# Second pass of a two-layer vision block: the feed-forward steps over 1024 tokens at a time

### What does this kernel compute?

```python
EXP_MUL, MAN_MUL = (5, 2)
EXP_ACC, MAN_ACC = (5, 10)
q_mul = lambda x: _float_quantize(x, EXP_MUL, MAN_MUL)
q_acc = lambda x: _float_quantize(x, EXP_ACC, MAN_ACC)

def _qlinear(x, W, b):
    y = q_acc(jnp.einsum('bsk,nk->bsn', q_mul(x), q_mul(W)))
    return q_acc(y + q_mul(b))

def _L1_ffn_ref(x, W1, b1, W2, b2):        # 96 -> 384 -> 96 channels
    h = jax.nn.relu(_qlinear(x, W1, b1))
    y = _qlinear(h, W2, b2)
    return y
```

### What does the change do?

A hidden unit of the second pass becomes one of three blocks over all 1024 tokens, in two neighbouring banks: two matmuls fill it, and one eviction, one bias and one cast work on it. The two pairs of banks, `flipped` and `scores_x`, take turns. Both halves of the mixing share the bank `work[0]`, and both transposes `work[1]`, so each half waits until the one before it is evicted. The lists of TensorE, ScalarE and VectorE are put into another order, and GpSimd forms the root of strip i+2 ahead of both output halves of strip i-1, where it stood between them.

```diff
-        h16s = [t[:, i, :] for t in (h16, h16c) for i in range(4)]
+        h16s = [t[:, 2 * i:2 * i + 2, :] for t in (h16, h16c) for i in range(2)]
+        hidden_pair = [flipped, scores_x]
             # TensorE
             def mix(i, u):
-                if i >= 1:
-                    pe.wait_ge(mixed.sem, mixed.at(i - 1, u + 1))
-                mm(work[u][:, 0:4 * C], simw_t[:, 2 * i + u, :], ...
+                if i + u >= 1:
+                    pe.wait_ge(mixed.sem, mixed.at(i, u))
+                mm(work[0][:, 0:4 * C], simw_t[:, 2 * i + u, :], ...
             def flip_zc(i, u):
-                if i >= 1:
-                    pe.wait_ge(zct_ready.sem, zct_ready.at(i - 1, u + 1))
+                pe.wait_ge(zct_ready.sem, zct_ready.at(i, u))
-                    last = mm(score[u][0:C, j * 128:(j + 1) * 128], ...
+                    last = mm(work[1][0:C, j * 128:(j + 1) * 128], ...
-            def hidden_c(i, h):
-                u, k = h // NK, h % NK
-                pe.wait_ge(zct_ready.sem, zct_ready.at(i, u + 1))
-                before = 2 * NK * i + h - 2
-                if before >= 0:
-                    pe.wait_ge(hc_evac.sem, hc_evac.at(0, before + 1))
-                mm(hidden_bank[h % 2], w1q[1][:, k * 128:(k + 1) * 128], z8ts[i % 2][:, u, :],
-                   start=True, stop=True).then_inc(hc_ready.sem, 1)
+            def hidden_c(i, k):
+                if k == 0:
+                    pe.wait_ge(zct_ready.sem, zct_ready.at(i, 2))
+                if NK * i + k >= 2:
+                    pe.wait_ge(hc_evac.sem, hc_evac.at(i, k - 1))
+                for u in range(2):
+                    last = mm(hidden_pair[(NK * i + k) % 2][:, u, :], w1q[1][:, k * 128:(k + 1) * 128],
+                              z8ts[i % 2][:, u, :], start=True, stop=True)
+                last.then_inc(hc_ready.sem, 1)
             def second_pass():
                 ...
+                hidden_c(0, 0)
+                hidden_c(0, 1)
+                mix(3, 0)
                 for i in range(N):
-                    for h in range(2 * NK):
-                        hidden_c(i, h)
-                        if i == 0 and h == 0:
-                            mix(3, 0)
-                        if h == 1 and i + 3 < N:
-                            mix(i + 3, 1)
-                        if h in (3, 5) and i + 1 < N:
-                            flip_zc(i + 1, h // 5)
-                        if h == 5 and i + 4 < N:
-                            mix(i + 4, 0)
-                        if h in (2, 4) and i >= 1:
-                            output_c(i - 1, h // 4)
+                    hidden_c(i, 2)
+                    if i + 1 < N:
+                        flip_zc(i + 1, 0)
+                    if i + 3 < N:
+                        mix(i + 3, 1)
+                    if i >= 1:
+                        output_c(i - 1, 0)
+                    if i + 1 < N:
+                        flip_zc(i + 1, 1)
+                    if i >= 1:
+                        output_c(i - 1, 1)
+                    if i + 1 < N:
+                        hidden_c(i + 1, 0)
+                        hidden_c(i + 1, 1)
+                    if i + 4 < N:
+                        mix(i + 4, 0)
             # ScalarE
-                run(h16s[at % H16], hidden_bank[h % 2], ACT.Copy).then_inc(hc_evac.sem, 1)
+                run(h16s[at % H16], hidden_pair[at % 2][:, :, :], ACT.Copy).then_inc(hc_evac.sem, 1)
-                run(h8s[i % 2][:, h % NK, h // NK, :], h16s[(2 * NK * i + h) % H16], ACT.Copy, saturate=False
+                run(h8s[i % 2][:, k, :, :], h16s[(NK * i + k) % H16], ACT.Copy, saturate=False
             def second_pass():
                 ...
                 for i in range(N):
-                    for h in range(2 * NK):
-                        hidden_c(i, h)
-                        if h >= 2:
-                            quantise_c(i, h - 2)
-                        elif i >= 1:
-                            quantise_c(i - 1, h + 4)
-                        if h in (3, 5) and i >= 1:
-                            output_c(i - 1, h // 2 - 1)
-                        if h == 4 and i + 1 < N:
-                            store_zc(i + 1, 0)
-                        if h == 0 and i >= 1:
-                            store_zc(i, 1)
+                    hidden_c(i, 0)
+                    if i >= 1:
+                        quantise_c(i - 1, 2)
+                    hidden_c(i, 1)
+                    if i + 1 < N:
+                        store_zc(i + 1, 0)
+                    quantise_c(i, 0)
+                    if i >= 1:
+                        output_c(i - 1, 0)
+                    hidden_c(i, 2)
+                    if i + 1 < N:
+                        store_zc(i + 1, 1)
+                    quantise_c(i, 1)
+                    if i >= 1:
+                        output_c(i - 1, 1)
             # VectorE
             def second_pass():
                 ...
-                for i in range(-1, N):
-                    for h in range(2 * NK):
-                        unit_at = 2 * NK * i + h + NK
-                        if 0 <= unit_at < 2 * NK * N and h < 4:
-                            hidden_c(unit_at // (2 * NK), unit_at % (2 * NK))
-                        if i + 3 < N and h < 2:
-                            mix(i + 3, h)
-                        if i + 3 < N and h in (2, 3):
-                            for t in STATS[h - 2]:
-                                stats_c(i + 3, t)
-                        if unit_at < 2 * NK * N and h == 4:
-                            hidden_c(unit_at // (2 * NK), unit_at % (2 * NK))
-                        if i + 2 < N and h >= 4:
-                            normalise_c(i + 2, h - 4)
-                        if unit_at < 2 * NK * N and h == 5:
-                            hidden_c(unit_at // (2 * NK), unit_at % (2 * NK))
+                mix(2, 0)
+                mix(2, 1)
+                for t in range(TILES):
+                    stats_c(2, t)
+                for u in range(2):
+                    normalise_c(1, u)
+                spreads_c(2)
+                for i in range(N):
+                    hidden_c(i, 0)
+                    for u in range(2):
+                        if i + 3 < N:
+                            mix(i + 3, u)
+                            for t in STATS[u]:
+                                stats_c(i + 3, t)
+                        if u == 0:
+                            hidden_c(i, 1)
+                    for u in range(2):
+                        if i + 2 < N:
+                            normalise_c(i + 2, u)
+                        if u == 0:
+                            hidden_c(i, 2)
                     if i + 3 < N:
                         spreads_c(i + 3)
             # GpSimd
             for i in range(N):
+                if i + 2 < N:
+                    root_of(i + 2)
                 for u in range(2):
                     if i >= 1:
                         output_c(i - 1, u)
-                    if u == 0 and i + 2 < N:
-                        root_of(i + 2)
```

More of the change, by code:

```diff
@@ L409, in build @@
         zct_ready = signal("zct_ready", 2)
[L410 to L413, removed]
+        hc_ready = signal("hc_ready", NK)
+        hc_evac = signal("hc_evac", NK)
+        hc_biased = signal("hc_biased", NK)
+        hc_quant = signal("hc_quant", NK)
         yc_ready = signal("yc_ready", 2)
@@ L1147, in mix @@
                 pe.wait_ge(st_ready.sem, st_ready.at(i // 2, 1))
-                if i >= 1:
-                    pe.wait_ge(mixed.sem, mixed.at(i - 1, u + 1))
+                if i + u >= 1:
+                    pe.wait_ge(mixed.sem, mixed.at(i, u))
                 pe.sem_inc(gate, 1)
-                mm(work[u][:, 0:4 * C], simw_t[:, 2 * i + u, :], mix_w[:, :, :].rearrange("p t c -> p (t c)"),
+                mm(work[0][:, 0:4 * C], simw_t[:, 2 * i + u, :], mix_w[:, :, :].rearrange("p t c -> p (t c)"),
                    start=True, stop=True).then_inc(mix_ready.sem, 1)
@@ L1155, in flip_zc @@
                 pe.wait_ge(zc_ready.sem, zc_ready.at(i, u + 1))
-                if i >= 1:
-                    pe.wait_ge(zct_ready.sem, zct_ready.at(i - 1, u + 1))
+                pe.wait_ge(zct_ready.sem, zct_ready.at(i, u))
                 pe.sem_inc(gate, 1)
                 for j in range(4):
-                    last = mm(score[u][0:C, j * 128:(j + 1) * 128], z8s[i % 2][:, 4 * u + j, :], ident8[:, :],
+                    last = mm(work[1][0:C, j * 128:(j + 1) * 128], z8s[i % 2][:, 4 * u + j, :], ident8[:, :],
                               start=True, stop=True)
                 last.then_inc(zct_flip.sem, 1)
-            def hidden_c(i, h):
-                u, k = h // NK, h % NK
-                pe.wait_ge(zct_ready.sem, zct_ready.at(i, u + 1))
-                before = 2 * NK * i + h - 2
-                if before >= 0:
-                    pe.wait_ge(hc_evac.sem, hc_evac.at(0, before + 1))
+            def hidden_c(i, k):
```

(47 more changed lines are left out.)

### What did one profiled run look like?

The page is one execution under the profiler, slowest core; times in us unless marked ns, Lnnn a source line. Parts: engine busy times, 40 slices in busy tenths (PEclk is TensorE's granted clock), DMA queues, the critical chain, the costliest instruction groups (busy, mean ns, idle before and its releaser), DMA issues.

```text
span 961.2 us, 41716 instructions; the slowest of 8 cores (948.9 to 961.2 us)
## 1 busy us (share of the span) xinstructions
PE 857.9 (89%) x16909; PEld 713.3 (74%) x16909; DVE 720.0 (75%) x2340; ACT 561.9 (58%) x1141; POOL 395.8 (41%) x685
## 2 busy tenths in 40 slices
PE   8689999999999999999999999999978985677665
PEld 7568888888788887888888888888758973344333
DVE  3454778878788787878879778767764895989983
ACT  2333474665646556475664756646353760899996
POOL 4040625356352554525456254530331000366675
PEclk9786999999999999999999999999987995877975
DMA  4362433434344353434424345242244210022211
GB/s 132 61 92 51 88 72 89 110 75 109 70 103 104 67 120 72 102 81 91 113 64 113 81 95 124 39 103 55 69 150 182 68 35 1 13 88 100 101 66 66
DMA packets 112825, 82.01 MB, mean 85 GB/s; under 512 B 88128, under 2 KB 98284, under 8 KB 112636
## 3 DMA queue, kind: packets, MB, share of 16 engines
q1 hardware_dynamic: 112636, 79.34, 34.2%
HBM read 43.13 MB, written 26.21 MB: 72 GB/s over the span
## 4 chain that ended last, share of the span: by engine, by line
PE 74%; DVE 9%; issue 7%; ACT 5%; DMA 2%; SPq 2%; POOL 1%; ACTq 0%; POOLq 0%; DVEq 0%
PE scores_x L820 12%; PE flipped L839 10%; PE pv L865 8%; PE bank L799 8%; PE pv L859 4%; PE bank L761 3%; PE misc L892 3%; PE bank L770 3%; PE flipped L1027 2%; PE bank L802 2%; PE bank L1151 2%; PE flipped L1038 2%; PE bank L750 2%; DMA v_kept<-v_new 1%; PE misc L880 1%
## 5 line engine op out<-in xcount | busy, mean ns | idle before, releaser
L1832 DVE TENSOR_REDUCE maxes<-scores_x 128x6 f32<-128x864 f32 x128 | 134.0, 1047 | 69.2 <-PE scores_x L820 69.1
L820 PE MATMUL scores_x<-keys,queries 64*64 64x144 f32 x3072 | 129.4, 298 | 8.1 <-DVE shifted L1840 4.9
L1398 ACT ACTIVATE probs<-flipped 128x384 f32<-128x384 f32 x128 | 62.2, 486 | 121.7 <-PE flipped L839 121.7
L1840 DVE TENSOR_TENSOR shifted<-scores_x,maxes 128x768 f32<-128x768 f32 x128 | 121.3, 948 | 0.0
L839 PE MATMUL flipped<-ident,shifted 128*128 128x128 f32 x768 | 113.8, 284 | 0.0
L820 PEld LDWEIGHTS scores_x<-keys,queries 64*64 64x64 f32 x3072 | 94.3, 136 | 22.0 <-issue 16.4
L865 PE MATMUL pv<-vmain,probs 128*64 128x17 f32 x3072 | 107.8, 209 | 2.0 <-issue 2.0
L865 PEld LDWEIGHTS pv<-vmain,probs 128*64 128x64 f32 x3072 | 105.8, 139 | 1.7 <-issue 1.7
L802 PE MATMUL bank<-xr,wq 97*32 97x64 f32 x2880 | 103.3, 225 | 0.6 <-issue 0.6
L799 PE MATMUL bank<-xt,wq 97*32 97x64 f32 x2880 | 103.2, 225 | 0.3 <-issue 0.3
L799 PEld LDWEIGHTS bank<-xt,wq 97*32 97x32 f32 x2880 | 87.5, 112 | 14.2 <-issue 12.4
(11 more groups left out here) (287 smaller groups left out, 2035.5 us busy)
## 6 DMA issues: line engine op xcount, KB each, us to landing
vmain<-v_kept SPq DMA_DIRECT2D x96, 102.0 KB, 2.4
v_kept<-v_new SPq DMA_DIRECT2D x16, 430.3 KB
xn_kept<-xn SPq DMA_DIRECT2D x16, 388.0 KB, 3.0
x_tok<-tok_dram SPq DMA_DIRECT2D x16, 384.0 KB, 3.9
x_kept<-x SPq DMA_DIRECT2D x16, 384.0 KB, 3.3
x_new<-x_dram SPq DMA_DIRECT2D x15, 409.2 KB
keys<-kst SPq DMA_DIRECT2D x96, 53.2 KB
queries<-xn_kept SPq DMA_DIRECT2D x13, 388.0 KB, 4.6
```

Of the source, the lines that this page charges most:

```text
L820: last = mm(score[e][64 * j:64 * j + 64, g * NKEY:(g + 1) * NKEY], queries[64 * e:64 * e + 64, par, g, w, :], keys[64 * e:64 * e + 64, g, ...
L1398: run(probs[:, p % 2, 0:NG, :].rearrange("p i n -> p (i n)"), flipped[:, 0, 0:NG * 128], ACT.Exp).then_inc(exp_ready.sem, 1)
L1832: V.tensor_reduce(maxes[:, p % 2, :, :], sc, AX.X, ALU.max).then_inc(max_ready.sem, 1)
L1840: V.tensor_tensor(shifted[:, p % 2, :, :].rearrange("p (e g) k -> p e g k", e=2), sc[:, :, :, 0:MAIN], maxes[:, p % 2, :, :, None].to_broa ...
```

### How fast was the old version?

| | |
|---|---|
| time, median of 3 runs | 966.2 us (964.38 to 968.19) |
| profiled execution's own time | 963.23 us |
| its span on the slowest core | 961.2 us (all cores 948.9 to 961.2) |
| TensorE busy | 857.9 us, 89% |
| VectorE busy | 720.0 us, 75% |
| ScalarE busy | 561.9 us, 58% |
| GpSimd busy | 395.8 us, 41% |

### What happened to the run time?

Change in run time: +1.0%.

The changed kernel takes 977.12 us, the kernel before 965.29 us (medians of 6 runs each, side by side). The ratio is 1.0103, with a 95% interval of 1.0055 to 1.0150; it is lower than that of the two medians because it goes by fast runs alone, without the changed kernel's run of 996.24 us, in which two cores of one die were slow. The change makes the kernel about 1% slower.

The account below looks back on a forecast made before the run. It took ScalarE to carry the second pass, VectorE close behind: 0.6 us over 13 steady strips is 8 us; a 2.5 us late start and 1 us drain leave 4.5 us. Forecast 961.5 us, range 953.5 to 969.

Parts of the forecast that it names:

- The saving on ScalarE: Second pass: wider evictions and casts save ScalarE 0 to 0.12 us for each of six pairs, 0.4 us in a strip.
- The size rule: ScalarE instructions grow by 0.10 us from 384 to 512 columns, so 1024 columns should take 1.00 us, 0.88 behind a neighbour.
- ScalarE carries the loop: Second pass: ScalarE sets the pace, VectorE close behind, so 0.6 us a strip over 13 steady strips is 8 us.
- The new order on TensorE: Steady strips: two hidden pairs go ahead of the mixing matmul, easing ScalarE's 1.02 us stop; gain counted 0.2 us a strip.
- The late start: Pass start: VectorE does strip 1's normalising and strip 2's statistics before the first bias, an estimated 2.5 us late.
- The drain: End of the second pass: the last strip drains in steps twice as long, a loss of about 1 us.
- The earlier root: GpSimd's root, formed earlier in the second pass, ends no wait that the prediction sees and counts nothing.
- The way to the other side: Sole mixing and flip banks make TensorE wait; ScalarE held 0.5 us more every strip gives about 974 us; slower: 0.17.

### Why was the prediction wrong?

The forecast was 961.5 us, slightly faster than before; the kernel became 1% slower. The main cause is two losses in the second pass, sixteen strips of 1024 tokens, which went from 148.3 to 158.6 us. About 8 us arise at its start, where the sole PSUM bank for the mixing holds up strip 0's transposes; a second bank there shortens the pass by 4.0 us. About 4 us arise over the steady strips, where the output matmuls stand behind a mixing that waits for VectorE, and where VectorE, not ScalarE, is now the fullest engine. The end of the pass is about 2 us quicker. With a second mixing bank for the first three strips, the first bias done earlier and the output matmuls put ahead of the mixing matmul, the pass took 148.4 us.

- **The saving on ScalarE, forecast at 0.4 us a strip, was right.** ScalarE's busy time in a strip fell from 7.86 to 7.46 us. With GpSimd's output steps cut to one channel in both kernels, so that ScalarE fills the strip in both, the changed strip took 7.47 us and the old one 7.87 us. The size rule held as well: 1.00 us was estimated for an eviction of 1024 columns, and it took 1.02 to 1.03 us, about 0.90 us to the start of its successor when that stands ready. The Trainium skill, in "ScalarE: Activation LUTs" under "What ACT_TABLE_LOAD costs", gives 0.833 ns a column and an overlap of about 93 ns between back-to-back instructions; the trace agrees, with 0.43 us for 512 more columns and about 0.12 us of overlap.

- **The step that failed: ScalarE carries the loop, so its saving is the strip's.** VectorE was 92% busy with ScalarE at 95%, and the prediction left VectorE's time as it was. It rose from 7.58 to 8.15 us a strip. Even with the output matmuls put ahead of the mixing, so that ScalarE no longer stood still for outputs, it waited 0.72 us a strip for VectorE's biases, and the strip took 8.31 us, as long as before the change. Where VectorE's normalising runs beside GpSimd's two output steps, four tiles mostly take 1.6 to 2.3 us instead of 1.03 us; the new order puts both of a strip's normalisings there. Before, it was mostly the short biases that met GpSimd. With GpSimd's steps cut to one channel the changed kernel's pass became 17.3 us shorter and the old one's 9.0 us. The wide bias in itself is a gain the prediction did not count: alone it takes 0.47 us, against two of 0.34 us. But the normalising takes that back: 36.3 us before, 58.2 us after, over the pass. It is VectorE's side that stretches: GpSimd's steps took 0.91 us as a rule and at most 1.02 us in the changed kernel. The Trainium skill, in "SBUF — State Buffer" under "Who interferes with whom", has VectorE's two-port modes and GpSimd share one pair of ports that the first to issue holds for its whole instruction. The trace agrees, though it does not show which mode an instruction ran in: a bias that started 0.05 us behind a GpSimd step of 0.91 us took 1.15 us instead of 0.47 and ended after it, while an addition and four statistics of VectorE that ran beside GpSimd's steps in the kernel before took 0.54 and 0.73 us, as they do alone.

- **The new order on TensorE, counted as a gain of 0.2 us a strip, was a loss.** The hidden matmuls did get out from behind the mixing of a later strip, where ScalarE used to stop for up to 1.26 us, 0.42 us a strip on average. But the output matmuls got in behind another mixing, which waits until VectorE has emptied the sole bank, and ScalarE stopped for up to 1.98 us, 0.89 us a strip on average. With the output put ahead of that mixing a strip fell from 8.65 to 8.31 us (8.29 before the change) and the pass by 4.8 us. In that run VectorE's biases also stopped meeting GpSimd, so the two effects are not separated.

- **The late start: seen, but with a third of its size.** The prediction gave it 2.5 us, for the first bias behind the normalising. The first cast came 7.9 us later. With a second bank for the first mixings it came 4.9 us earlier and the pass was 4.0 us shorter. With one bank, TensorE's mixing of strip 1's second half waits until VectorE has normalised strip 0 and added strip 1's first half, and strip 0's transposes stand behind that mixing: they started 11.1 us after the first mixing instead of 7.3. All that while the granted clock stayed at 0.50, the lower level, which before the change it left 1.2 to 4.5 us after the first mixing. Doing the first bias ahead of the normalising, on top of the second bank, moved the bias by 2.9 us, close to the 2.5 us of the forecast, but the first cast by only 0.9 us and the pass by nothing. The cast stood behind an eviction of transposes that the normalising feeds. So the prediction's cause is not refuted; what it left out is the sole bank, which it had named as a danger to every strip and priced at nothing at the start. The other 2.2 us of the late first cast are not pinned to one edit.

- **The drain.** From the start of the last cast to the end it took 7.0 us against 5.7 us, near the forecast loss of 1 us; but two of the last strips, in which VectorE has no more mixing to do, took 7.3 and 6.8 us (8.2 and 8.3 us before), and the end as a whole gave 1.9 us back.

- **The earlier root.** In the steady strips the normalising starts at least 1.0 us after the root is done (0.9 us before the change), so in neither kernel does it wait. No run tested the root's order alone.

- **The way to the other side** that the prediction named was 974 us, if the waits on the sole banks held ScalarE up by 0.5 us a strip more than before. It pointed at the right engines and about the right time. ScalarE's waits for matmul results in the steady strips did rise by about that much, from 0.42 to 0.89 us for the outputs alone. What it did not see is the start and VectorE's longer normalising. No run gave the mixing a second bank in the steady strips, so the bank's part there stays open.

### What carries over to other kernels?

When two engines are both above 90% busy, a saving on one is worth only the distance to the other, and the forecast must redo the second engine's sum, too. That sum is not fixed: a reordering decides which of VectorE's instructions meet GpSimd's, and the same four normalisings took 1.03 or 2.24 us by that alone. And a bank given up for wider work should be looked at first where the pipeline is still empty: there nothing hides the wait, whatever stands behind it in the engine's list is late too, and most of the time does not come back (4.0 of 4.9 us).

### What did the runs show of the hardware that was not expected?

- Beside GpSimd VectorE's normalising can take twice as long: in a long strip it took 2.19 + 2.24 = 4.4 us instead of 2.1 us, beside four GpSimd steps of 0.91 to 0.99 us. GpSimd lost little: the longest of these steps took 1.02 us in the changed kernel and 1.27 us in the kernel before.
- The bias over 1024 sixteen-bit columns takes 0.47 us, against 0.34 us for 512: the second half of the columns costs 0.13 us on VectorE, but about 0.43 us in an eviction on ScalarE (0.60 to 1.03 us).
- With GpSimd's steps cut to one channel ScalarE's own instructions became longer: in the steady strips, as means of each core, evictions went from 1.03 to between 1.07 and 1.11 us in the changed kernel, and from 0.60 to between 0.63 and 0.67 us in the old one. Why stays open; the gains of those two runs are, if anything, understated by it.
- One PSUM bank more or less changed TensorE's granted clock. In the kernel before TensorE ran four mixings back to back (5.46 us), and the clock first reached the upper level 1.2 to 4.5 us after VectorE's first mixing; in the changed kernel it had idle time between the mixings, 5.09 us of it in one piece, and the clock stayed at the lower level for 18.6 to 28.5 us. With a second bank for the first mixings of the changed kernel it rose after 1.5 to 4.5 us again.
